# Adding the two rotary products of q on DVE instead of in PE's accumulation

**Profile.** How to read it: one execution, slowest core, us unless ns; L and a number is a source line. 1 busy time by engine, 2 the same in 40 slices (tenths; PEclk the granted TensorE clock), 3 DMA queues, 4 the chain that set the end, 5 groups by cost and what they waited for, 6 DMA issues and landing times. The chain is left out here.

```text
span 1758.1 us, 33189 instructions
## 1 busy us (share of the span) xinstructions
PE 1512.6 (86%) x10332; PEld 930.5 (53%) x10332; DVE 1238.6 (70%) x2707; ACT 875.0 (50%) x2096; POOL 883.9 (50%) x939
## 2 busy tenths in 40 slices
PE   3399999999979599999999798299999619888895
PEld 1156666666634366666666444145555316656674
DVE  4578888888856488889888664644544267797854
ACT  1367777777722377777777422033433204333343
POOL 3468887888611488878788310431323163234210
PEclk9799999999989799999999898599999859999898
DMA  4011010100010101111101320000000000000001
GB/s 125 6 29 29 19 27 21 27 21 21 23 50 0 32 20 25 27 27 27 26 18 28 101 51 0 0 1 0 0 0 1 0 0 1 1 0 0 0 1 48
DMA packets 35677, 36.51 MB, mean 21 GB/s; under 512 B 6208, under 2 KB 25751, under 8 KB 35607
## 3 DMA queue, kind: packets, MB, share of 16 engines
q1 hardware_dynamic: 35606, 35.64, 8.2%
HBM read 14.66 MB, written 2.10 MB: 10 GB/s over the span
## 5 line engine op out<-in xcount | busy, mean ns | idle before, releaser
L948 ACT ACTIVATE scratch<-bank,big,scratch 128x128 f32<-128x128 f32 x512 | 229.1, 459 | 70.4 <-DVE big L1242 70.4
L684 POOL TENSOR_TENSOR scratch<-scratch,pow_half 128x8 f32<-128x8 f32 x128 | 212.1, 1657 | 10.8 <-POOL scratch L680 0.3
L711 POOL TENSOR_TENSOR big<-big 128x512 f32 (+1 forms) x128 | 163.1, 1274 | 24.2 <-DVE big L1260 13.1
L1093 ACT ACTIVATE scratch<-bank,scratch 128x512 f32<-128x512 f32 x128 | 81.9, 684 | 156.4 <-PE bank L2039 139.9
L1686 PE MATMUL bank<-scratch 128*128 128x512 f32 x256 | 133.5, 625 | 26.3 <-DMA scratch<-big 16.9
L1253 DVE TENSOR_TENSOR_SCAN big<-big,bank 128x512 f32<-128x512 f32 x128 | 152.9, 1195 | 2.3
L2039 PEld LDWEIGHTS bank<-scratch 128*128 128x128 f32 x1024 | 127.1, 198 | 47.1 <-issue 37.9
L2039 PE MATMUL bank<-scratch 128*128 128x128 f32 x1024 | 129.8, 283 | 20.1 <-DVE scratch L1592 18.3
L1752 PE MATMUL bank<-big,scratch 128*128 (+1 forms) x256 | 133.1, 602 | 0.0
L1803 PE MATMUL bank<-big,scratch 128*128 (+1 forms) x256 | 131.3, 594 | 0.3 <-DVE big L1260 0.3
L2032 PE MATMUL bank<-scratch 128*128 128x512 f32 x256 | 126.6, 629 | 0.0
(11 more groups left out here) (243 smaller groups left out, 3331.2 us busy)
## 6 DMA issues: line engine op xcount, KB each, us to landing
scratch<-scratch SPq DMA_DIRECT2D x112, 128.0 KB, 2.3
big<-in_L_attn_x SPq DMA_DIRECT2D x16, 256.0 KB, 4.6
scratch<-in_L_attn_W SPq DMA_DIRECT2D x4, 512.0 KB
scratch<-big SPq DMA_DIRECT2D x16, 128.0 KB, 2.3
out<-scratch SPq DMA_DIRECT2D x4, 512.0 KB, 3.2
scratch<-big SPq DMA_DIRECT2D x16, 127.8 KB, 2.3
scratch<-in_L_ffn_wqkv SPq DMA_DIRECT2D x2, 768.0 KB
scratch<-in_L_attn_h_w SPq DMA_DIRECT2D x4, 256.0 KB
```

The costliest lines, as they stand in the source:

```text
L684: pool.tensor_tensor(rnorm[:, m % 2, h8], sumsq_c[:, h8], pow_half[:, 0:HEADS], ALU.pow).then_inc(rnorm_done.sem, 1)
L711: pool.tensor_tensor(batch(y_all, b), batch(y_all, b), ch[:, s % 2], ALU.add).then_inc(y_added.sem, 1)
L948: ins = act.activation(probs[:, eo, r], bank[4 + eo][:, r * KEYS:(r + 1) * KEYS], ACT.Exp, scale=rnorm[:, m % 2, HEADS + h:HEADS + h + 1], ...
```

**Old kernel.**

| | before |
|---|---|
| median of 3 runs | 1761.65 us (1761.54 to 1761.93) |
| profiled execution | 1759.77 us |
| its span | 1758.1 us |
| PE busy | 1512.6 us (86%) |
| PE weight loads | 930.5 us (53%) |
| DVE busy | 1238.6 us (70%) |
| ACT busy | 875.0 us (50%) |
| POOL busy | 883.9 us (50%) |

**Reference program.**

```python
BATCH, SEQ, DIM = 8, 512, 128; HEADS, DIM_HEAD, WINDOW, DEPTH = 8, 64, 64, 2

def rotate_half(x):
    x1, x2 = jnp.split(x, 2, axis=-1)
    return jnp.concatenate([-x2, x1], axis=-1)

def _layer(x, wqkv, qs, ksc, wo, ...):
    q, k, v = split(shift_token(x) @ wqkv)       # (b, heads, n, 64)
    q = l2norm(q) * qs
    k = l2norm(k) * ksc
    q = q * cos * scale + rotate_half(q) * sin * scale
    k = k * cos / scale + rotate_half(k) * sin / scale
    o = local_attention(q, k, v)                 # softmax over this window and the one before
    x = x + o @ wo
    ...                                          # gated feed-forward part

# beside it, per state n of 16:
#   h_t = exp(A_n * delta_t) * h_(t-1) + B_t * u_t;   y_t += C_t * h_t
```

**Change tried.** DVE still writes the product with the sines (its two halves) into `rot_q[:, 1]`. The product with the cosines is written in place, into the PSUM bank that holds q, once the other product is done, and a third step adds bank and `rot_q[:, 1]` into `rot_q[:, 0]`. PE then transposes that one part, in four passes instead of eight. `q_rotary_parts` is now a count between DVE's own instructions, two per tile, and a new count `q_rotated` tells PE. The order of the calls in `turn` is unchanged on every engine.

```diff
-        q_rotary_parts = count("q_rotary_parts", TU)
+        q_rotary_parts = count("q_rotary_parts", 2 * TU)
+        q_rotated = count("q_rotated", TU)
...
                     dve.wait_ge(qkT_filled.sem, qkT_filled.at(it, 2 * m))
                     dve.tensor_tensor(o[:, 1, :, 0:H2], qb[:, :, H2:HD], rot[:, 1, t, 0:H2].unsqueeze(1).to_broadcast([P, HEADS, H2]), ALU.mult)
-                    dve.tensor_tensor(o[:, 1, :, H2:HD], qb[:, :, 0:H2], rot[:, 1, t, H2:HD].unsqueeze(1).to_broadcast([P, HEADS, H2]), ALU.mult)
-                    dve.tensor_tensor(o[:, 0], qb, rot[:, 0, t].unsqueeze(1).to_broadcast([P, HEADS, HD]), ALU.mult).then_inc(q_rotary_parts.sem, 1)
+                    dve.tensor_tensor(o[:, 1, :, H2:HD], qb[:, :, 0:H2], rot[:, 1, t, H2:HD].unsqueeze(1).to_broadcast([P, HEADS, H2]), ALU.mult).then_inc(q_rotary_parts.sem, 1)
+                    dve.wait_ge(q_rotary_parts.sem, q_rotary_parts.at(it, 2 * m + 1))
+                    dve.tensor_tensor(qb, qb, rot[:, 0, t].unsqueeze(1).to_broadcast([P, HEADS, HD]), ALU.mult).then_inc(q_rotary_parts.sem, 1)
+                    dve.wait_ge(q_rotary_parts.sem, q_rotary_parts.at(it, 2 * m + 2))
+                    dve.tensor_tensor(rot_q[:, 0], bank[0][:, :], rot_q[:, 1], ALU.add).then_inc(q_rotated.sem, 1)
...
                 def turn_qk(it, m, w):
 
-                    done = (q_rotary_parts, k_rotated)[w]
+                    t, done = ((rot_q, q_rotated), (rot_k, k_rotated))[w]
                     pe.wait_ge(done.sem, done.at(it, m + 1))
                     for r in range(PAIRS):
-                        if w:
-                            ins = pe.transpose(bank[1][:, r * P:(r + 1) * P], rot_k[:, 0, r * P:(r + 1) * P], ident[:])
-                        else:
-                            for part in range(2):
-                                ins = pe.matmul(bank[0][:, r * P:(r + 1) * P], rot_q[:, part, r * P:(r + 1) * P], ident[:],
-                                                start=(part == 0), stop=(part == 1), is_transpose=True)
+                        ins = pe.transpose(bank[w][:, r * P:(r + 1) * P], t[:, 0, r * P:(r + 1) * P], ident[:])
                     ins.then_inc(qkT_filled.sem, 1)
```

**Predicted.** A loop through DVE and PE was taken to bound each tile: DVE 5.55, handover about 0.1, PE 6.79, so 12.44 us against 12.14, plus up to 0.1; 0.2 to 0.35 us over 62 tiles gave 1776 us, range 1762 to 1788.

**Effect.** The kernel now needs 1.6% more time.

| | before | after |
|---|---|---|
| median | 1761.79 us (4 runs, 1761.54 to 1763.37) | 1789.37 us (4 runs, 1788.40 to 1790.74) |
| ratio of the runs | | 1.0155, 95% interval 1.0138 to 1.0173 |
| span of the profiled execution | 1758.1 us | 1787.5 us |
| first to last scan, layer 1 | 92.7 to 479.2: 386.5 us | 92.1 to 492.3: 400.2 us |
| first to last scan, layer 2 | 601.7 to 988.0: 386.3 us | 615.2 to 1015.2: 400.0 us |

The kernel is 27.6 us slower. The two attention loops hold 13.7 us each of it; from the last scan of layer 1 to the first of layer 2 lie 122.5 us before and 122.9 after. Behind the last scan of layer 2 the profiled execution after is 2.2 us longer (772.3 us against 770.1), which no run explains.

What follows compares the result with a forecast made beforehand.

Steps and rivals of the forecast that it cites:

- A loop, not the busy shares, sets the pitch: Attention tiles: a loop through DVE and PE sets the pitch, 12.14 us: 4.71 on DVE, 0.21 between, 7.22 on PE.
- The addition and its two waits cost about 0.84 us of DVE time: Rotation of q on DVE: one 128x512 operation, 0.68 us, plus two dependences and handovers, about 0.84 us per tile.
- PE gives back 0.43 us: Turn of q on PE: four passes instead of eight, 0.44 us instead of 0.87, so 0.43 us less per tile.
- The slack before the turn is at most 0.21 us: Between the last q product on DVE and PE's turn of q: at most 0.21 us, falling to about 0.1.
- The forecast of 14 us for the loop: Both attention loops: pitch grows 0.2 to 0.35 us per tile, 12 to 22 us over 62 tiles, 1776 us in all.
- the 0.1 us that it allowed on top: DVE's waits elsewhere in the tile let it keep up only just, so up to 0.1 us per tile was added.
- Nothing else is added on DVE: DVE's side of the loop: grows only by the addition and its two dependences, from 4.71 to 5.55 us.
- The way to the other side, 1735 us: DVE's idle time absorbs the addition, PE alone sets the pitch, 62 times 0.43 us come off; faster had chance 0.12.

**Why the prediction was right in direction and too low in size.**

The change was forecast to slow the kernel from 1761.65 us to 1776, with a range of 1762 to 1788. It took 1789.37. The main cause is that the addition on DVE lies on a loop. The loop goes from `scan_out` (the DVE step that multiplies the scanned states by C) over the rotation of q on DVE and PE's transposes of it (the turn of q) through the next tile's work on PE, up to the matmul with C, which releases the next `scan_out`. The addition made the loop longer by more than PE's shorter turn gave back. On top came a collision with POOL that the prediction did not have. Three numbers show it, each the time from first to last scan in both layers together: 772.8 us before, 800.2 us after, 787.2 us after with POOL's two half products of k and their addition left out. The same cut took 1.2 us from the kernel before. So of the 27.4 us, 11.8 to 13.0 belong to the collision and the other 14.4 to 15.6 to the loop.

**A loop, not the busy shares, sets the pitch: right for the changed kernel.** With the addition alone, PE's eight passes kept, the kernel took 1804.01 us, and PE waited 0.54 us per tile for DVE; so both engines' work counts. In the changed kernel the loop is 5.80 us on DVE, 0.05 of handover and 6.84 on PE, 12.69 us in all. The kernel before is a simpler case. PE was busy for 200.00 of the 200 us from 700 to 900 us and set the pitch alone, with some slack on DVE's side. With PE's saving alone the kernel took 1735.64 us.

**The addition and its two waits cost about 0.84 us of DVE time: right.** From the first sine product to the end of the rotation it was 1.33 us (758.02 to 759.35) and is 2.19 us (788.85 to 791.04), 0.86 more. The addition itself takes 0.69.

**PE gives back 0.43 us: somewhat high.** From the turn's start to `scan_out` it was 7.22 us and is 6.84, a gain of 0.38.

**The slack before the turn is at most 0.21 us: nearly.** In the next tile of the kernel before the products end at 771.49 us and the turn begins at 771.79, 0.30 later. The handover is now 0.05 us, so about 0.25 us were there to use up. Timeline of the kernel before, for this and the point above:

```profile
758.02 0.40 DVE L1193 TENSOR_TENSOR scratch<-bank,scratch 128x256 f32<-128x256 f32 x1
...
770.81 0.68 DVE L1195 TENSOR_TENSOR scratch<-bank,scratch 128x512 f32<-128x512 f32 x1
...
771.79 1.04 PE L1702 MATMUL bank<-ident,scratch 128*128 128x128 f32 x8
```

With these the loop grows by 0.86 - 0.38 - 0.25 = 0.23 us, times 62 tiles 14 us. The changed kernel with POOL's work on k cut ran at 12.47 us, against 12.22 before, and 14.4 us longer than before from first to last scan.

**The forecast of 14 us for the loop: near the measured 14.4 to 15.6 partly by luck.** The prediction's terms make 12.44 us out of 12.14, which is 0.30 us per tile or 19 us, and 25 with the 0.1 us that it allowed on top. Its 0.2 to 0.35 us per tile and its 1776 us lie lower than its own sum. That sum is 0.07 us per tile above the 0.23 worked out here. It lets the change use up 0.11 us of slack where 0.25 were there, and this outweighs the addition, taken 0.02 too low, and PE's gain, taken 0.05 too high.

**Nothing else is added on DVE: wrong, and this is the step that failed.** The prediction let DVE's side grow by the addition and its two dependences only, and gave no reason why the instructions around them would keep their length. The second `negmax` of the tile (the small step that makes the negative row maxima, four elements per partition, both inputs in SBUF) takes 0.39 us instead of 0.16. Its next instruction starts 0.31 us behind it instead of 0.08, and both lie between `scan_out` and the turn. That is 0.23 us per tile on the loop, 14 us over 62 tiles if each were as long; the mean over all, 97 ns more for each of the two per tile, gives 12 us, and 11.8 to 13.0 were measured.

The cause is a shift in phase. POOL starts its second half product of k 2.4 us after `norm_k`, the DVE step that feeds it, in both kernels (765.24 to 767.66 before, 783.94 to 786.35 after). `scan_out`, and the `negmax` 1.38 us behind it, kept their place behind PE: `scan_out` starts 6.35 us after PE begins the projections that follow the turn, in both kernels (760.43 to 766.78 before, 778.89 to 785.24 after). `norm_k`, and POOL with it, came later: 4.81 us after the same point before, 5.05 us after it now. The addition stands ahead of the DVE work (a scan, the sums of squares) that POOL's root and then `norm_k` wait for; the sums of squares start 2.08 us after that point (at 780.97), where it had been 1.81 (at 762.24). Of the timeline of the kernel after:

```profile
778.40 0.66 PE L1702 MATMUL bank<-ident,scratch 128*128 128x128 f32 x4 [0.54 <-DVE scratch L1199]
...
778.89 2.04 PE L1690 MATMUL bank<-scratch 128*128 128x512 f32 x4
...
784.12 1.02 PE L1802 MATMUL bank<-big,scratch 128*128 x2
```

So the `negmax` starts 0.27 us after POOL's instruction begins, no longer 0.50, and does not end before POOL's instruction does: 786.62 + 0.39 = 787.01 us, beside 786.35 + 0.64 = 786.99. In the kernel with PE's saving alone it ended with it too, at 774.24 beside 774.22 us and at 786.18 beside 786.17. In the kernel with the addition alone it started 0.51 us after POOL's instruction and took 0.16 us. The same holds beyond the tiles shown: in 46 to 50 tiles each of these kernels and of the kernel before it started 0.25 to 0.52 us after POOL's instruction and ended 0.01 to 0.04 us after its end. So the kernel before stood at the edge: from a start at 0.50 us the usual 0.16 us end with POOL's instruction, and any earlier start is paid for. With POOL's half products taken away the `negmax` took 0.16 us and the loop lost the 0.22 us.

The Trainium skill, SBUF — State Buffer, section "Who interferes with whom", says that a VectorE instruction with two SBUF inputs contends with a GpSimd instruction that reads SBUF. The Trainium skill, SBUF — State Buffer, section "Summary: rules for kernel authors", says that of such a pair the second one to issue is fully blocked until the first finishes. By that rule, the traces agree: the `negmax` starts later, reads both inputs from SBUF, and ends 0.01 to 0.02 us after POOL's instruction in the three cases above. That `scan_out`, of whose two tensor inputs one is in a PSUM bank, is spared is seen in the same loop: at 785.24 us it ran beside POOL and took 0.75 us, as ever.

**The way to the other side, 1735 us, was priced right but did not happen.** The price is that of the kernel with PE's saving alone. The way needed DVE to reach the rotation earlier by using up its idle time. That idle time lies behind the turn of q, between the steps that wait for ACT, POOL and PE, and not on the part of the loop where the addition stands.

Not shown is where some 4 of the 9 us lie that the kernel before lost when POOL's rotation of k was cut; the traces place 5.3, of which 1.2 are between the scans and 2.9 ahead of the first.

**What to carry to other kernels.**

Find the loop that closes through two engines, and price a move between them by what each side of the loop gains; a busy share of nine tenths says neither that an engine is the bound nor that it has room. Then shift the other engines against each other by the slack that you use up, and look at what now coincides: waiting in an untouched instruction of 0.16 us cost 11.8 to 13.0 us here, beside 14.4 to 15.6 for the edit itself. Small instructions of DVE with both inputs in SBUF, on a critical path and beside a busy POOL, are the ones to check.

**What the runs showed of the hardware.**

POOL does not hold up a small DVE instruction with both inputs in SBUF whenever it is busy. In the changed kernel with POOL's half products of k and their addition left out, the second `negmax` (772.45 us, 0.16 us) ran inside POOL's power of eight elements per partition (772.34 us, 1.66 us) and was not delayed, 0.11 us after that had begun. In the changed kernel itself the first `negmax` (782.95 us, 0.16 us) ran inside the power at 782.16 us. Against the 128x256 products, which took 0.64 us, it was delayed to their end. The Trainium skill, SBUF — State Buffer, section "Summary: rules for kernel authors", lets the later instruction of such a pair wait until the first finishes. The traces differ for the power, and the measurement decides; the start and end that the profile gives for instructions on POOL are rough.

A dependence between two DVE instructions of the rotation cost about 0.12 us. An independent instruction started 0.08 to 0.09 us before the end of the one ahead of it (758.34 + 0.41 = 758.75, beside 758.67 before the change), a dependent one 0.04 us after it (789.16 + 0.41 = 789.57, then 789.61).
